# Token mixing with two 64-row products side by side, in a transformer kernel on eight cores

**Profiler page.** How to read it: one execution, slowest core, us unless ns; L and a number is a source line. 1 busy time by engine, 2 the same in 40 slices (tenths; PEclk the granted TensorE clock), 3 DMA queues, 4 the chain that set the end, 5 groups by cost and what they waited for, 6 DMA issues and landing times.

```text
span 612.1 us, 13033 instructions; the slowest of 8 cores (608.1 to 612.1 us)
## 1 busy us (share of the span) xinstructions
PE 501.1 (82%) x5153; PEld 332.8 (54%) x5153; DVE 400.0 (65%) x1027; ACT 309.8 (51%) x625; POOL 197.0 (32%) x225
## 2 busy tenths in 40 slices
PE   3679985769899798998989989898988998888473
PEld 2232234436585565856657566675746766464342
DVE  3576725676786867768676687756877676775403
ACT  2234541153656646566465665647565574655520
POOL 6001221351432614335141442514326141451201
PEclk9686877889999999999989999899998999988886
DMA  6600000611224112141121411215102101020000
GB/s 160 175 2 0 2 1 15 191 70 36 70 77 147 56 36 70 62 147 70 36 70 54 155 71 35 70 37 171 65 25 86 37 35 53 18 72 1 1 1 13
DMA packets 31546, 38.16 MB, mean 62 GB/s; under 512 B 4142, under 2 KB 20428, under 8 KB 30716
## 3 DMA queue, kind: packets, MB, share of 16 engines
q1 hardware_dynamic: 31484, 37.32, 18.9%
HBM read 18.24 MB, written 0.20 MB: 30 GB/s over the span
## 4 chain that ended last, share of the span: by engine, by line
PE 64%; DVE 16%; ACT 13%; issue 4%; POOL 1%; DMA 1%; DVEq 0%; ACTq 0%; POOLq 0%; SPq 0%
PE ps L1144 11%; PE ps L1138 10%; PE ps L1076 9%; PE ps L1127 6%; PE ps L1167 6%; PE ps L1006 3%; ACT L607 3%; DVE arena L775 3%; PE ps L884 3%; DVE a_nmax L690 2%; PE ps L911 2%; ACT gate L607 2%; PE ps L962 2%; PE ps L1107 2%; DVE rnorm L742 2%
## 5 line engine op out<-in xcount | busy, mean ns | idle before, releaser
L484 POOL TENSOR_TENSOR prob<-prob,rnorm 128x512 f32<-128x512 f32 x36 | 37.7, 1048 | 214.3 <-DVE prob L808 214.3
L775 DVE TENSOR_TENSOR arena<-ps,rot_l 128x512 f32<-128x512 f32 x144 | 95.0, 673 | 8.9 <-PE ps L1076 8.9
L1076 PE MATMUL ps<-xs,w_qk_sb 128*128 128x128 f32 x576 | 82.5, 288 | 13.8 <-DVE xs L846 8.0
L1076 PEld LDWEIGHTS ps<-xs,w_qk_sb 128*128 128x128 f32 x576 | 73.2, 197 | 22.0 <-DVE xs L846 11.5
L586 ACT ACTIVATE arena<-ps 128x512 f32<-128x512 f32 x72 | 43.0, 598 | 80.9 <-PE ps L1138 80.9
L1138 PE MATMUL ps<-pt,xtk 128*128 128x512 f32 x144 | 76.5, 638 | 5.7 <-ACT pt L581 5.7
L1144 PE MATMUL ps<-arena,vo 128*128 128x128 f32 x576 | 69.1, 278 | 0.7 <-ACT arena L586 0.7
L1144 PEld LDWEIGHTS ps<-arena,vo 128*128 128x128 f32 x576 | 65.7, 192 | 3.1 <-ACT arena L586 1.5
L553 ACT ACTIVATE arena<-ps 128x512 f32<-128x512 f32 x72 | 43.1, 598 | 39.7 <-DVE arena L775 39.5
L581 ACT ACTIVATE pt<-pt_away 32x256 f32<-32x256 f32 x144 | 59.6, 414 | 2.1
L800 DVE TENSOR_TENSOR k_hat<-k_hat,ps 128x1024 f32<-128x1024 f32 x18 | 22.0, 1222 | 47.7 <-PE ps L1107 47.7
(11 more groups left out here) (146 smaller groups left out, 821.9 us busy)
## 6 DMA issues: line engine op xcount, KB each, us to landing
arena<-arena SPq DMA_DIRECT2D x144, 128.0 KB, 2.1
w_qk_sb<-in_dram SPq DMA_DIRECT2D x6, 1024.0 KB, 5.3
w_vt_sb<-in_dram SPq DMA_DIRECT2D x6, 512.0 KB, 4.3
w_o_sb<-in_dram SPq DMA_DIRECT2D x6, 512.0 KB, 5.6
w_sb<-in_dram SPq DMA_DIRECT2D x6, 341.0 KB
rot<-in_dram SPq DMA_DIRECT2D x1, 768.0 KB, 5.9
w_sb<-in_dram SPq DMA_DIRECT2D x6, 128.0 KB
arena<-in_dram SPq DMA_DIRECT2D x1, 512.0 KB, 4.8
```

The source lines that it names most:

```text
L484: nc.gpsimd.tensor_tensor(probs, probs, each_head(by), ALU.mult).then_inc(scaled.sem, 1)
L775: nc.vector.tensor_tensor(t12[:, n, part, :].rearrange("p (c n) -> p c n", n=P), ps_r[use_of("r", ("project", n, u))[0] % 2].rearrange("p ...
L1076: ins = nc.tensor.matmul(ps_r[at % 2][:, P * j:P * (j + 1)], w_qk_sb[:, layer % 2, 4 * n + j, :], xs[:, WIN + P * tile:WIN + P * (tile + 1 ...
```

**Starting point.**

| | us |
|---|---|
| time, median of 3 runs (lowest to highest) | 613.27 (610.64 to 618.07) |
| the profiled execution: its own time | 613.78 |
| its span on the slowest core (all cores) | 612.1 (608.1 to 612.1) |
| busy: TensorE matmul, weight load | 501.1, 332.8 |
| busy: VectorE, ScalarE, GpSimd | 400.0, 309.8, 197.0 |
| the mixing products, line 1138: matmul, 144 instructions | 76.5 |
| the copies of z, line 586: 72 instructions | 43.0 |
| the copies of the turned tokens, line 562, from 137 to 587 us | 12.7 |

**Reference program.**

```python
def local_attention(q, k, v):            # 16 heads of width 64, windows of 32 tokens
    ...                                  # each window looks at itself and the window before it
    sim = jnp.einsum('bhwie,bhwje->bhwij', bq, bk2) * QK_SCALE
    sim = jnp.where(mask, -jnp.finfo(sim.dtype).max, sim)
    attn = jax.nn.softmax(sim, -1)
    out = jnp.einsum('bhwij,bhwje->bhwie', attn, bv2)
...
for i in range(DEPTH):                   # DEPTH = 6
    x = attn_layer(shift_tokens(x), Wqkv[i], q_scale[i], k_scale[i], Wo[i]) + x
    x = ffn_layer(shift_tokens(x), ln_g[i], ln_b[i], W1[i], b1[i], W2[i], b2[i]) + x
```

**Change tried.**

`xtk` loses its zero rows and its half index; the tokens of all 128 rows are copied at once. Each mix reads 64 rows of `xtk` and of `pt` (rows 0 to 63 for windows 0 and 1, rows 64 to 127 for windows 2 and 3), and its PSUM bank is chosen by that row half. TensorE's order becomes mix 0, mix 2, nback, project 1, spread, mix 1, mix 3, and ScalarE's copies of z follow in the order 0, 2, 1, 3, the second of them behind "nrows" (the copy of nback's result that "spread" reads). One memset of the set-up goes.

```diff
--- before.py
+++ after.py
@@ -78,8 +78,8 @@
             self.eng.wait_ge(sem, value)
 
 TENSOR_STEPS = [
-    ("project", 0, 0), ("mix", 0, 2), ("mix", 1, 2), ("nback", 0, 1), ("mix", 2, 2), ("spread", 0, 1),
-    ("project", 1, 0), ("mix", 3, 2), ("score", 0, 1), ("score", 1, 1), ("out", 0, 2), ("project", 2, 0),
+    ("project", 0, 0), ("mix", 0, 2), ("mix", 2, 2), ("nback", 0, 1), ("project", 1, 0),
+    ("spread", 0, 1), ("mix", 1, 2), ("mix", 3, 2), ("score", 0, 1), ("score", 1, 1), ("out", 0, 2), ("project", 2, 0),
     ("mean", 0, 2), ("vo", 1, 1), ("var", 0, 2), ("project", 3, 0), ("rows", 0, 2), ("xturn", 0, 1), ("vo", 2, 1),
     ("hid", 0, 2), ("sums", 0, 0), ("refill", 0, 0), ("nturn", 0, 0), ("down", 0, 2), ("vo", 0, 0), ("vo", 3, 1),
 ]
@@ -96,7 +96,7 @@
     ("square", 0, 0), ("exp", 0, 1), ("exp", 1, 1), ("center", 0, 2), ("xsq", 0, 2), ("square", 1, 0), ("vocopy", 1, 1),
     ("square", 2, 0), ("bias", 0, 2), ("xcopy", 0, 1), ("square", 3, 0), ("vocopy", 2, 1), ("gelu", 0, 2),
     ("gelu", 1, 2), ("nevac", 0, 0), ("gelu", 2, 2), ("move", 0, 1), ("move", 1, 1), ("zcopy", 0, 1), ("vocopy", 3, 1),
-    ("vocopy", 0, 0), ("zcopy", 1, 1), ("nrows", 0, 0), ("zcopy", 2, 1), ("zcopy", 3, 1),
+    ("vocopy", 0, 0), ("nrows", 0, 0), ("zcopy", 2, 1), ("zcopy", 1, 1), ("zcopy", 3, 1),
 ]
 GPSIMD_STEPS = [
     ("add", 0, 0), ("add", 1, 0), ("add", 2, 0), ("add", 3, 0), ("scale", 0, 0), ("scale", 1, 0), ("power", 0, 1),
@@ -168,7 +168,7 @@
         sinv = sb("sinv", [P, 2, 2, PAIRS])
         pt_away = sb("pt_away", [P, HEADS * WIN])
         pt = sb("pt", [P, 2, HEADS * WIN])
-        xtk = sb("xtk", [P, 2, 2, 2, P])
+        xtk = sb("xtk", [P, 2, 2, P])
         xc = sb("xc", [P, P])
         xsq = sb("xsq", [P, P])
         xn = sb("xn", [P, P])
@@ -304,7 +304,7 @@
 
         block = ctx.enter_context(nc.Block())
 
-        SET_UP = 11
+        SET_UP = 10
         PROJ_CONSTS, CONSTS = 7, 10
         ROUNDS = [(0, TK), (1, TK), (1, TK)] + [(1 + t, 2 + t) for t in range(TT)]
 
@@ -443,7 +443,6 @@
             nc.gpsimd.memset(x1s[:, 0:1], 0.0).then_inc(set_up, 1)
             nc.gpsimd.memset(k_hat[:, :, 0:WIN], 0.0).then_inc(set_up, 1)
             nc.gpsimd.memset(pt_away[:, :], 0.0).then_inc(set_up, 1)
-            nc.gpsimd.memset(xtk[:, :, :, :, :], 0.0).then_inc(set_up, 1)
             pool.wait_ge(consts_in, 16 * CONSTS)
             nc.gpsimd.tensor_copy(band_bf[:, :, :], band).then_inc(set_up, 1)
 
@@ -557,10 +556,7 @@
                     act.wait_ge(mixed.sem, mixed.at(u - 2, 3))
                     act.wait_ge(x_turned.sem, x_turned.at(u))
                     turned = ps_r[use_of("r", ("xturn", 0, u))[0] % 2][:, 0:2 * P].rearrange("p (a d) -> p a d", d=P)
-                    for half in range(2):
-                        rows = slice(64 * half, 64 * half + 64)
-                        ins = nc.scalar.activation(xtk[rows, u % 2, half, :, :], turned[rows, :, :], ACT.Copy)
-                    ins.then_inc(x_copied.sem, 1)
+                    nc.scalar.activation(xtk[:, u % 2, :, :], turned, ACT.Copy).then_inc(x_copied.sem, 1)
                 elif kind == "nevac":
                     act.wait_ge(n_turned.sem, n_turned.at(u - 1))
                     act.wait_ge(summed.sem, summed.at(u))
@@ -583,7 +579,7 @@
                 elif kind == "zcopy":
                     act.wait_ge(attended.sem, attended.at(u - 2))
                     act.wait_ge(mixed.sem, mixed.at(u, n))
-                    nc.scalar.activation(z[:, u % 2, :, WIN * n:WIN * (n + 1)], ps_z[n % 2].rearrange("p (h n) -> p h n", n=WIN), ACT.Copy).then_inc(z_copied.sem, 1)
+                    nc.scalar.activation(z[:, u % 2, :, WIN * n:WIN * (n + 1)], ps_z[n // 2].rearrange("p (h n) -> p h n", n=WIN), ACT.Copy).then_inc(z_copied.sem, 1)
                 elif kind == "vocopy" and tile == TT - 1 and layer + 1 < DEPTH:
 
                     act.wait_ge(attended.sem, attended.at(u - TT))
@@ -1128,14 +1124,14 @@
                     ins.then_inc(scored.sem, 1)
                 elif kind == "mix":
 
-                    before = use_of("z", (kind, n, u))[1]
-                    if n == 0 or before[0] != "mix":
-                        wait_bank(before)
-                    if n >= 2:
-                        wait_bank(("mix", n - 2, u))
+                    if n == 0:
+                        wait_bank(use_of("z", (kind, n, u))[1])
+                    if n % 2:
+                        wait_bank(("mix", n - 1, u))
                     pe.wait_ge(x_copied.sem, x_copied.at(u))
                     pe.wait_ge(moved.sem, moved.all(u, range(2)))
-                    nc.tensor.matmul(ps_z[n % 2], xtk[:, u % 2, n // 2, n % 2, :], pt[:, n % 2, :], start=True, stop=True).then_inc(mixed.sem, 1)
+                    rows = slice(2 * WIN * (n // 2), 2 * WIN * (n // 2 + 1))
+                    nc.tensor.matmul(ps_z[n // 2], xtk[rows, u % 2, n % 2, :], pt[rows, n % 2, :], start=True, stop=True).then_inc(mixed.sem, 1)
                 elif kind == "out":
                     pe.wait_ge(z_copied.sem, z_copied.all(u, range(4)))
                     pe.wait_ge(vo_copied, 4 * (layer + 1))
```

**Effect.** The kernel now needs 0.51% more time.

| | before | after |
|---|---|---|
| time, median of 20 runs each (lowest to highest), us | 614.97 (610.64 to 622.8) | 618.68 (613.45 to 656.76) |
| the profiled execution: its own time, us | 613.78 | 614.22 |
| its span on the slowest core (all cores), us | 612.1 (608.1 to 612.1) | 612.5 (605.3 to 612.5) |

The ratio of after to before is 1.0051 with a 95% interval of 1.0027 to 1.0074: the kernel became slower by half a per cent. (The ratio leaves disturbed runs out, so it is not that of the two medians.)

The account below looks back on a forecast made before the run. TensorE was taken to set the pace across the transformer layers, a unit lasting about 25 us. Savings of 8 x 0.7 + 10 x 0.35 = 9 us led to 605 us, 595 to 612 us in 8 of 10 cases.

Parts of the forecast that it names:

- Two f32 products in disjoint row halves overlap: Mixing products of a unit, as two pairs: four matrix instructions take about 1.0 us instead of 1.72 us.
- the bf16 pair: Two 52-row, 384-column products took 0.34 us, against 0.60 us for two whole-height 512-column ones; f32 expected to do the same.
- Most of the freed time turns into waits: From mixes to scores: of some 1.5 us less TensorE work per unit, most won't reach the end.
- the split: VectorE's split, needed by the norm product (nback), is ready 1.43 us after the mixes began; today the mixes cover that wait.
- the copy of vo: In ten passes nback waits for this copy, behind the first copy of z, leaving about 0.35 us saved.
- the keys' scaling: VectorE work the scores need, 1.22 us plus about 0.2 us hand-overs; a 1.0 us pair covers it, TensorE idles about 0.4.
- 9 us are saved in 18 units: Whole kernel: 8 passes at 0.7 us plus 10 at 0.35 us, together 9 us.
- the sum: Mixes' start to scores: 1.5 + 0.17 + 1.09 + 0.55 + 1.45 = 4.8 us against 5.44 us, 0.7 us saved.
- The granted clock stays: Implicit throughout the kernel: the saving has no clock term; a lower clock appears only in the strongest counter-case.
- the strongest counter-case: f32 halves run serially, weight loads exposed, idle spots lower the clock for a few per cent of layers: about 622 us; no own chance.
- The merged token copy and the memset lie off the path: Merged copy of turned tokens and dropped set-up memset: claimed off the path, no size given.

**Why the prediction was wrong.**

It forecast 605 us, a gain of 1.3%, and gave slower by over 2% 4 in 100. Measured is 618.7 us beside 615.0 us, a ratio of 1.0051 (1.0027 to 1.0074).

**The main cause: at the end of the kernel, where TensorE has little to do, the mixing products on 64 rows leave it at 1.2 GHz for longer, and that takes back most of what the layers gain.** The layers between the first and the 16th output product gained 5.4 us (390.7 to 385.3). From the 16th of the 18 output products to the end the kernel took 74.8 us before and 79.1 us after (medians over the cores), with 29.0 and 49.1 us of it at 1.2 GHz. The 32 instructions of the last output product took 6.42 us instead of 3.84 us on core 4. In the kernel before, nothing but the height of the last two units' mixes changed, from 128 to 64 rows, they are still made one after the other, and the kernel became 1.4% slower (1.0072 to 1.0207), its end 79.7 us with 45.9 us at 1.2 GHz. The other way round, the changed kernel with 128 rows in those two units had an end of 73.1 us and took 612.1 us, 0.3% under before (0.9934 to 1.0002) and 0.8% under the change.

The steps, one by one:

- *Two f32 products in disjoint row halves overlap, as the bf16 pair in the first attention layer does.* Right: four matrix instructions took 1.13 us instead of 1.88 us (1.72 us in the chain; forecast about 1.0), and the mixes' busy time fell from 76.5 to 45.9 us. The Trainium skill, "TensorEngine Tiling (Array Packing)", Key Properties, says that different tiles can run their weight loads and products in parallel; the trace agrees.
- *Most of the freed time turns into waits, for the split, for the copy of vo and for the keys' scaling.* Right in kind: these three waits of TensorE grew by 20.4 us.
- *9 us are saved in 18 units: 0.7 us in eight passes, 0.35 us in ten.* Nearly twice too large. Between output products at full clock the passes without a copy of vo saved 0.45 us and those with one 0.17 us, which makes 5.3 us in 18 units; a layer went from 77.70 to 76.92 us, 0.8 us where the sum says 1.4. The mask product ahead of the scores was left out of the sum: it now stands alone on the path with its whole 0.39 us, where the mix ahead of it used to hide half (0.22 us in the chain before). These 0.17 us are all that is missing in a pass with a copy of vo. In the others the norm product also began later than forecast, 1.57 us after the end of the projection ahead of the mixes in place of 1.5; the stretch from there to the mask product took 4.81 us, forecast 4.8.
- *The granted clock stays.* This step failed, and it decided the sign. The sum has no term for the clock, and no reason for leaving it out: the end lost 4.3 us, with 49.1 us at 1.2 GHz in place of 29.0. The clock came only in the strongest counter-case, tied there to the row halves running one after the other, and for a few per cent of the layers. They overlapped, the layers kept their clock (6.8 us at 1.2 GHz, 10.2 before), and it fell at the end all the same. The last four slices of the page before, with a clock of 8886 in tenths and TensorE's busy share at 8473, were there to be read as a place where a change to TensorE's work could cost clock.
- *The merged token copy and the memset lie off the path.* The runs agree: the changed kernel with 128 rows in the last two units has the two-part copy and the memset of before again, and its full-clock layer took 76.92 us too.

Of the 12 us between the gain forecast (9) and the loss measured (about 3), the layers' smaller gain accounts for about 4 and the clock of the end for about 4; the rest is not located (see what stays open).

Is it the new order? No: alone, with 128 rows, it took 615.0 us (ratio 0.9977 to 1.0059) and its end 73.4 us. Is it that TensorE is busy for less time? Not that alone: with 64 rows in the old order the mixes last as long as before (589 ns an instruction, against 593) and the kernel was 2.5% slower (1.0209 to 1.0298), at a mean granted clock of about 0.90 against 0.92. But more products there did help: unused bf16 products in the idle spots of the last two units shortened the changed kernel's end to 72.2 us (the kernel as a whole took 614.3 us, ratio to before 0.9991 to 1.0032). The Trainium skill, "TensorE: Matmul & The Clock Gate", What's actually happening, says that the gate goes by how busy the array has been recently. Here products of equal length and number on half the rows left a lower clock behind them: the profile's busy time did not tell the two kernels apart, the granted clock did.

What stays open. In the profiled execution of the change (614.2 us, the second fastest of its 20) the layers' gain is 1.1 us more than the end's loss, but the measured time is up by half a per cent. The start doesn't settle it. From the first projection to the first output product all kernels with the new order took 45.7 to 47.0 us (medians of one execution's cores) against 44.3 us of before; but in that execution of before the first projection came at 101.2 us, in all others at 99.3 to 99.6, and counted from the span's start the first output product came at 145.9 us in before and at 145.7 in the change. The kernel with 128 rows in the first two units too took 46.2 us for this stretch, so the mixes' height doesn't explain its length; and the kernel before with only its last two units changed, whose start is that of before, took 45.3 us, so part of it is chance. What did grow is the distance of the slowest core, which sets the time, from the median one: the median core took 608.5 us in the runs of before that were timed with the experiments and 610.2 us in those of the change, the slowest 611.6 and 615.8 us (medians over the runs). With 128 rows in the last two units the median core took 605.8 and the slowest 610.4 us. In two profiled executions (fillers, 128 rows at both ends) the slowest core was the one whose first output product had come last. Why the cores scatter more wasn't tried.

**What to carry to other kernels.**

Before making TensorE's work smaller, read the granted clock by stretch: where it already wavers because TensorE is thinly used (pipeline fill and drain), products on fewer rows can cost more at the lower clock than they save. Two products in disjoint row halves do run side by side and are worth it where TensorE is full; in the thin stretches keep the full-height form, or fill the idle spots with unused products, and time both. And count in the sum what stands behind the shortened work: here two thirds of the freed time became waits for ScalarE and VectorE.

**What the runs showed of the hardware.**

- Mixing products on 64 rows of the array, equal in number, columns and duration to those on 128 rows (589 against 593 ns an instruction), were followed by a lower granted clock, although the tokens in the other 64 rows were zeros and added nothing to the result: with all mixes so 81.0 us at the end, 50.3 of them at 1.2 GHz, against 74.8 and 29.0 us; with eight of 72 so, 79.7 and 45.9 us.
- In the full layers the same change costs hardly any clock: 6.8 us of 385.3 us at 1.2 GHz with the change, 10.2 of 390.7 us before.
- Unused bf16 products in the idle spots of two units brought the end's time at 1.2 GHz from 49.1 to 18.3 us and shortened that end by 6.9 us.
- Two f32 products of 512 columns, two matrix instructions each, took 1.13 us in disjoint row halves, 1.88 us on all rows.
